# Post-norm attention and gated MLP on eight cores: row 12's late probabilities transposed by TensorE, late values by pairs of rows

**Profiler page.** How to read it: one execution, slowest core, us unless ns; L and a number is a source line. 1 busy time by engine, 2 the same in 40 slices (tenths; PEclk the granted TensorE clock), 3 DMA queues, 4 the chain that set the end, 5 groups by cost and what they waited for, 6 DMA issues and landing times.

```text
span 2526.0 us, 35956 instructions; the slowest of 8 cores (2493.7 to 2526.0 us)
## 1 busy us (share of the span) xinstructions
PE 2357.4 (93%) x11072; PEld 1069.9 (42%) x11072; DVE 1524.8 (60%) x2640; ACT 745.5 (30%) x1449; POOL 408.9 (16%) x635
## 2 busy tenths in 40 slices
PE   4877797998999999999999998999999999999998
PEld 1334443443444444444444443444444444444443
DVE  2468455876888883667773320478886777603344
ACT  3468412654666661014440000012122122100000
POOL 5767400000000000101110100001111111110000
PEclk9989898998999999999999999999999999999999
DMA  9999998989999996859997899929996666577767
GB/s 157 157 199 166 177 261 195 166 145 146 159 159 157 174 148 171 239 105 167 183 180 150 161 138 116 181 41 158 153 170 87 86 89 91 91 162 149 142 156 202
DMA packets 467242, 387.31 MB, mean 153 GB/s; under 512 B 334320, under 2 KB 362992, under 8 KB 464752
## 3 DMA queue, kind: packets, MB, share of 16 engines
q0 software_dynamic: 71280, 168.39, 44.8%
q1 hardware_dynamic: 395776, 216.63, 41.2%
HBM read 391.29 MB, written 73.40 MB: 184 GB/s over the span
## 4 chain that ended last, share of the span: by engine, by line
PE 71%; DMA 12%; issue 4%; DVE 4%; SPq 4%; ACT 2%; POOL 2%; DVEq 0%; ACTq 0%; POOLq 0%
PE SC L1194 8%; PE SA L1194 8%; PE SB L1194 6%; PE SD L1194 6%; PE SA L1249 6%; PE SD L1249 6%; PE SC L1249 6%; PE SB L1249 6%; PE SD L1133 5%; PE SC L1133 3%; PE SC L1051 3%; DMA PTo<-PGo 2%; DMA PTo<-P 2%; SPq L600 2%; DMA dw<-wd 2%
## 5 line engine op out<-in xcount | busy, mean ns | idle before, releaser
L1575 DVE TENSOR_REDUCE nmx<-SA 128x1 f32<-128x1024 f32 (+1 forms) x176 | 181.9, 1038 | 55.5 <-PE SA L1023 37.3
L1368 ACT ACTIVATE P<-SA,nmx 128x1024 bf16<-128x1024 f32 x128 | 142.6, 1114 | 154.3 <-DVE nmx L1575 153.4
L1575 DVE TENSOR_REDUCE nmx<-SB 128x1 f32<-128x384 f32 (+7 forms) x176 | 132.6, 759 | 38.7 <-PE SB L1029 37.9
L1646 DVE TENSOR_SCALAR dw<-dw 128x2048 bf16<-128x2048 bf16 x40 | 27.5, 693 | 204.1 <-DMA dw<-wd 204.1
L1533 ACT COPY zt<-SA 128x512 f32<-128x512 f32 x8 | 4.7, 586 | 475.8 <-PE SA L1249 471.7
L1133 PE MATMUL SD<-yT,uw 128*128 128x512 f16 x512 | 132.6, 385 | 0.0
L1133 PE MATMUL SD<-yT,gw 128*128 128x512 f16 x512 | 131.4, 382 | 0.2 <-issue 0.2
L930 POOL DMA_DIRECT2D a_0a<-wg x128 | 67.8, 531 | 371.7 <-PE SA L1194 196.2
L1194 PE MATMUL SA<-yT,a_0a 128*128 128x512 f16 x512 | 120.9, 379 | 0.6 <-DVE zt L1708 0.6
L1194 PE MATMUL SC<-yT,a_1a 128*128 128x512 f16 x512 | 120.9, 379 | 0.3 <-DVE zt L1708 0.3
L1194 PE MATMUL SA<-ys_m,a_0a 128*128 128x512 f16 x512 | 121.0, 379 | 0.0
(11 more groups left out here) (281 smaller groups left out, 4713.0 us busy)
## 6 DMA issues: line engine op xcount, KB each, us to landing
a_0a<-wg POOLq DMA_DIRECT2D x128, 256.0 KB, 5.4
a_1a<-wu POOLq DMA_DIRECT2D x128, 256.0 KB, 6.8
dwf<-wd POOLq DMA_DIRECT2D x43, 512.0 KB, 8.0
dw<-wd POOLq DMA_DIRECT2D x40, 512.0 KB, 13.9
z_d<-zy SPq DMA_DIRECT2D x72, 256.0 KB, 5.1
rl<-z_d SPq DMA_DIRECT2D x72, 256.0 KB, 8.4
zy<-y_d SPq DMA_DIRECT2D x64, 256.0 KB, 12.0
gw<-wg POOLq DMA_DIRECT2D x24, 512.0 KB, 6.9
```

The lines of the kernel that those rows point to most:

```text
L1368: s.activation(probs(h, i)[:, k0:k1], score_bank(st)[:, 0:k1 - k0], AF.Exp, bias=nmx[:, g % 4, c, i % 4:i % 4 + 1], accum_out=lsum[:, g % ...
L1575: v.tensor_reduce(nmx[:, g % 4, c, i % 4:i % 4 + 1], score_bank(st)[:, 0:k1 - k0], AX.X, ALU.max, negate=True).then_inc(vM, 1)
L1646: v.tensor_scalar(buf[:, :], buf[:, :], -128.0, None, ALU.add).then_inc(vWd, 1)
```

**Timings so far.**

| what | value |
|---|---|
| median of 3 runs | 2527.39 us (2519.4 to 2532.01) |
| profiled execution, its own time | 2527.92 us |
| its span on the slowest core (core 3) | 2526.0 us |
| spans of the 8 cores | 2493.7 to 2526.0 us |
| TensorE matmul busy | 2357.4 us, 93% |
| VectorE busy | 1524.8 us, 60% |
| ScalarE busy | 745.5 us, 30% |
| GpSimd busy | 408.9 us, 16% |
| software DMA queue, share of 16 engines | 44.8% |
| hardware DMA queue, share of 16 engines | 41.2% |

**Task.**

```python
# one layer, x: (8, 2048, 2048); 16 heads, 128 columns each
c_kv = x @ W_dkv;  x_dq = x @ W_dq
k_rope = rope(x @ W_kr);  q_nope = x_dq . W_qc;  q_rope = rope(x_dq . W_qr)
k_nope = c_kv . W_uk;     v = c_kv . W_uv
score = q_nope . k_nope + q_rope . k_rope        # causal, 2048 x 2048 per head
attn = softmax(score / sqrt(128))
x = layernorm(x + concat_heads(attn . v) @ W_o)
# gate, up, down: int32 weights, (w - 128) * scale; HID = 5632
x = layernorm(x + down(silu(gate(x)) * up(x)))
```

**Patch.** Row 12 of each late head no longer goes through the DMA queue. Four "turns" (4, 4, 4 and 1 blocks of 128 keys) in steps 4 to 7 of the next head multiply its blocks with the identity into PSUM bank 3, and ScalarE copies each turn into PTo. Late values are split into two pairs of rows, each key block 256 columns wide, four such parts in a step where two parts of 512 stood; the second pair waits for its own rows alone. The semaphores of some late weight slots change names and counts (not shown).

```diff
--- before.py
+++ after.py
@@ -139,6 +139,14 @@
     return same[-1] if same else -1
 
 
+def value_parts(g):
+
+    kbs = 4 * group_at(g)[1] + 4
+    if g < NG0:
+        return list(range(kbs))
+    return [(0, kb) for kb in range(kbs - 2)] + [(1, kb) for kb in range(kbs)]
+
+
 def plan_values(first, end, lag, per, gap):
 
 
...
@@ -146,9 +154,9 @@
     s = first
     for g in [g for g in range(NG) if first <= LAST[g] < end]:
         s = max(s, LAST[g] + lag)
-        kbs = 4 * group_at(g)[1] + 4
-        for kb in range(0, kbs, per):
-            follow[s] = [(g, k) for k in range(kb, min(kb + per, kbs))]
+        parts = value_parts(g)
+        for a in range(0, len(parts), per):
+            follow[s] = [(g, part) for part in parts[a:a + per]]
             s += 1
         out[g] = s
         s += gap
...
@@ -156,7 +164,7 @@
 
 
 AV0, OUT0 = plan_values(0, NS0, LAG0, 2, 0)
-AV1, OUT1 = plan_values(NS0, NSTEP, LAG1, 2, 1)
+AV1, OUT1 = plan_values(NS0, NSTEP, LAG1, 4, 1)
 END0 = OUT0[NG0 - 1] + 3
 END1 = OUT1[NG - 1] + 1
 HEAD1 = {OUT1[g]: g for g in OUT1}
...
@@ -168,6 +176,18 @@
             AHEAD, (_s - NS0 + 1) * MIXED // (NSTEP - NS0))
     else:
         UNITS[_s] = UNITS[_s - 1] + 6
+
+
+BY_PE = 12
+TURNS = [range(b, min(b + 4, BY_PE + 1)) for b in range(0, BY_PE + 1, 4)]
+TURN_AT = 4
+
+
+def turn_of(s):
+
+
+    h, f = divmod(s - NS0 - 16 - TURN_AT, 16)
+    return (h, f) if 0 <= h < NH and f < len(TURNS) else None
 
 
 NTH = sum(u % 4 == 1 for u in range(UNITS[END1 - 1] // 16))
...
@@ -423,14 +443,17 @@
                 return SP4[i // 2][:, (i % 2) * 512:(i % 2) * 512 + 512]
             return SP4[(2, 0, 1, 2)[i - 4]]
 
+        turn_bank = BK[3]
+
         def value_bank(g):
             return BK[6 + g % 2] if g < NG0 else BK[4]
 
 
 
 
-        pP, pS, pO, pV, pW, pU, pC, pD = (
-            sem(n) for n in ("pP", "pS", "pO", "pV", "pW", "pU", "pC", "pD"))
+        pP, pS, pO, pQ, pV, pW, pU, pC, pD = (
+            sem(n) for n in ("pP", "pS", "pO", "pQ", "pV", "pW", "pU", "pC", "pD"))
+        pX, aX = sem("pX"), sem("aX")
 
 
 
...
@@ -593,10 +612,13 @@
 
                 h, j = group_at(g)
                 for i in range(4 * j, 4 * j + 4):
+                    if g >= NG0 + 2 and i % 4 == 0:
+                        q.wait_ge(pQ, g - NG0 - 1)
+                    if i == BY_PE:
+                        continue
                     q.wait_ge(gN, 4 * g + i % 4 + 1)
-                    if i % 4 == 0:
-                        if g >= NG0 + 2:
-                            q.wait_ge(pO, g - 1)
+                    if g >= NG0 + 2 and i % 4 == 2:
+                        q.wait_ge(pO, g - 1)
                     q.dma_start_transpose(
                         probs_t(g)[:, 0:i + 1, (i % 4) * 128:(i % 4) * 128 + 128],
                         probs(h, i)[:, :]).then_inc(dT1[i - 8], 16)
...
@@ -877,7 +899,8 @@
                     for i in range(4):
                         g.wait_ge(dT1[i], 16 * NH)
                 elif n < 5:
-                    for i in range(4, 8):
+                    g.wait_ge(pX, len(TURNS) * NH)
+                    for i in range(5, 8):
                         g.wait_ge(dT1[i], 16 * NH)
                 elif n < 6:
                     g.wait_ge(pO, NG - 1)
...
@@ -1008,6 +1031,8 @@
                 SC = score_bank(s)
                 k0, k1 = chunk_keys(i, c)
                 late = s >= NS0
+                if late and h > 0 and (i, c) == (BY_PE, 1):
+                    t.wait_ge(aX, len(TURNS) * h)
                 if late and i == 8 and c == 0:
                     t.wait_ge(dH1[h % 2], 48 * (h // 2 + 1))
                 if late and s < NS0 + 2:
...
@@ -1032,39 +1057,65 @@
 
             def values(g, kb):
                 h, j = group_at(g)
-                late = g >= NG0
                 if kb == 0:
-                    if late:
-                        wait_row_transposed(t, g, h + 1)
+                    wait_group_transposed(t, g, h // NPG[j] + 1)
+                    if g == 0:
+                        t.wait_ge(dCn, 64)
+                    if g >= 2:
+                        t.wait_ge(vO, g - 1)
+                r0 = max(0, kb - 4 * j)
+                for r, n in ((0, 2), (1, 1), (2, 2), (3, 1)):
+                    if r < r0 or (r % 2 == 1 and r > r0):
+                        continue
+                    step = 4 * j + r + 1
+                    at0 = 4 * j * r + r * (r + 1) // 2 + kb
+                    m = t.matmul(
+                        value_bank(g)[:, r * 128:(r + n) * 128], cN[:, kb, :],
+                        PT[j, h % 2][:, at0:at0 + step * (n - 1) + 1:step, :],
+                        start=kb == 0 and r == 0, stop=kb == 4 * j + 3)
+                if kb == 4 * j + 3:
+                    m.then_inc(pO, 1)
+
+            def pair_values(g, pair, kb):
+
+
+                h, j = group_at(g)
+                r, end = 2 * pair, 4 * j + 2 * pair + 1
+                if kb == 0:
+                    if 4 * j + r == BY_PE:
+                        t.wait_ge(aX, len(TURNS) * (h + 1))
+                    else:
+                        t.wait_ge(dT1[4 * (j - 2) + r], 16 * (h + 1))
+                    t.wait_ge(dT1[4 * (j - 2) + r + 1], 16 * (h + 1))
+                    if pair == 0:
                         if g == NG0:
                             t.wait_ge(vX, 32)
                         else:
                             t.wait_ge(aO, g - NG0)
-                    else:
-                        wait_row_transposed(t, g, h // NPG[j] + 1)
-                        if g == 0:
-                            t.wait_ge(dCn, 64)
-                        if g >= 2:
-                            t.wait_ge(vO, g - 1)
-                r0 = max(0, kb - 4 * j)
-                if late:
-                    m = t.matmul(value_bank(g)[:, r0 * 128:512], cN[:, kb, :],
-                                 probs_t(g)[:, kb, r0 * 128:512],
-                                 start=kb == 0, stop=kb == 4 * j + 3)
-                else:
-
-
-                    for r, n in ((0, 2), (1, 1), (2, 2), (3, 1)):
-                        if r < r0 or (r % 2 == 1 and r > r0):
-                            continue
-                        step = 4 * j + r + 1
-                        at0 = 4 * j * r + r * (r + 1) // 2 + kb
-                        m = t.matmul(
-                            value_bank(g)[:, r * 128:(r + n) * 128], cN[:, kb, :],
-                            PT[j, h % 2][:, at0:at0 + step * (n - 1) + 1:step, :],
-                            start=kb == 0 and r == 0, stop=kb == 4 * j + 3)
-                if kb == 4 * j + 3:
-                    m.then_inc(pO, 1)
+                a = (r + (kb == end)) * 128
+                b = (r + 2) * 128
+                m = t.matmul(value_bank(g)[:, a:b], cN[:, kb, :],
+                             probs_t(g)[:, kb, a:b],
+                             start=pair == 0 and kb == 0,
+                             stop=pair == 1 and kb == end)
+                if kb == end:
+                    m.then_inc(pO if pair else pQ, 1)
+
+            def turn_row(h, f):
+
+
+                g = NG0 + 2 * h + 1
+                if f == 0:
+                    t.wait_ge(gN, 4 * g + 1)
+                    t.wait_ge(aE, NS0 + 16 * h + 16)
+                n = len(TURNS) * h + f
+                if n > 0:
+                    t.wait_ge(aX, n)
+                for kb in TURNS[f]:
+                    m = t.matmul(turn_bank[:, kb % 4 * 128:kb % 4 * 128 + 128],
+                                 P1[BY_PE][:, kb * 128:(kb + 1) * 128], idb[:, :],
+                                 start=kb == TURNS[f][0], stop=kb == TURNS[f][-1])
+                m.then_inc(pX, 1)
 
             def head_values(g):
 
...
@@ -1293,8 +1344,10 @@
             for s in range(NS0, END1):
                 if s < NSTEP:
                     scores(s)
-                for g, kb in AV1.get(s, ()):
-                    values(g, kb)
+                if turn_of(s):
+                    turn_row(*turn_of(s))
+                for g, (pair, kb) in AV1.get(s, ()):
+                    pair_values(g, pair, kb)
                 for n in range(UNITS[s - 1], UNITS[s]):
                     if n == UNITS[s - 1] + 3 and s in HEAD1:
                         head_values(HEAD1[s])
...
@@ -1358,7 +1411,9 @@
                 if c == 0 and st < NS0 and i % 4 == 0 and h >= NPG[i // 4]:
                     n = NPG[i // 4]
                     s.wait_ge(dT0[i // 4, h % n], 16 * (h // n))
-                if c == 0 and st >= NS0 and h >= 1:
+                if c == 0 and st >= NS0 and h >= 1 and i == BY_PE:
+                    s.wait_ge(pX, len(TURNS) * h)
+                elif c == 0 and st >= NS0 and h >= 1:
                     s.wait_ge(dT1[i - 8], 16 * h)
                 if st >= NS0 and h == 0 and i == 12 and c == 0:
                     s.wait_ge(dYb[0], 64)
...
@@ -1373,6 +1428,14 @@
                     s.wait_ge(vF, 5 * (g - NG0) + 2)
```

(22 more changed lines are left out.)

**Forecast.** The prediction took TensorE to set the time in the late rows' stage. Transposes 11 us, plus stalls 45, less 8 coming back, less 25 saved, gave +23 us, so 2549 us, range 2505 to 2582.

**Outcome.** The kernel now needs 1.8% more time.

The changed kernel is slower. The medians are 2599.35 us (4 runs, 2572.61 to 2838.21) against 2529.7 us (4 runs, 2519.4 to 2639.06); some executions of either kernel were slowed by a lower clock on one die, so the ratio is taken from the undisturbed ones: 1.0182, 95% interval 1.0136 to 1.0227, about 46 us. The profiled execution took 2572.61 us, its slowest core (core 6) spans 2570.7 us, the 8 cores 2546.1 to 2570.7 us.

What follows compares the result with a forecast made beforehand.

Steps and rivals of the forecast that it cites:

- The term of the stall: TensorE waits at the second and fourth turn for ScalarE's copy behind an exponential: about 3 us per head, 15 heads, 45 us.
- 8 that were to come back: Some 8 us of the 45 us stall were to return because later score waits of TensorE shrink.
- The transposes, 11 us: Added TensorE work: 13 transposes of 128 columns per head, 0.053 us each, 208 of them, 11 us.
- The saving of 25 us: Late values' DMA waits for rows 12 to 15, 16.2 us, and some 8 us of slower clock, nearly all saved.
- TensorE is busy 96 to 98%: In the late rows' stage TensorE sets the time; what it can't fill are waits in its own instruction order.
- The way to the other side: Stalls mostly absorbed, half a microsecond per head left: 2521 us, or 2510; faster by over 0.5% had chance 0.2.
- That pairs leave the cost of the products alone: Splitting late values into pairs of rows leaves their columns as they are; no time was added for it.

**Why the prediction held, and where its sum was off.**

The prediction was 2549 us with a range of 2505 to 2582, slower with a chance of 0.55. The profiled execution took 2572.6 us and the ratio is 1.0182: slower, in the range, but by 46 us where 23 were forecast.

- **The main cause is TensorE's wait at the turns.** (A "turn" is up to four blocks of row 12 transposed by TensorE into one PSUM bank, which ScalarE must copy out before the next turn. "The late steps" is the time from the first to the last product of the units in bank SD, the median of 8 cores: 557.8 us before, 603.9 us after.) The prediction said that each turn waits for the copy of the turn before, that ScalarE makes this copy behind the exponential of its step, and that TensorE so stands at the second and fourth turn. This is what happened: 31 waits, 48 us on every core, one of 1.54 and one of 1.08 us in the head that the timeline shows, where 1.5 twice were forecast. With the turn moved to the end of its step, and nothing else changed, the late steps took 553.7 us and not 603.9, and the whole kernel 1.0014 times the time before. With ScalarE's copy put ahead of its exponential they took 558.7 us.
- **The term of the stall, 45 us less 8 that were to come back, was sized too low.** Moving the turn to the end of its step gives back 50.2 us. The recorded waits at the turns fell by 42 of them (47.9 to 5.7 us). Each wait costs more than its record says: the last product before the second turn starts at 713.35 and has 128 columns, and its record ends 0.22 us later, yet the next product could have started 0.055 us after it, as products behind such a one do elsewhere in this timeline (0.05 to 0.06 us). TensorE lost 715.10 - 713.40 = 1.70 us there, not 1.54, and 1.25 for 1.08 at the fourth turn. 31 such differences of 0.165 us are 5 us, an estimate from these two stops, and 4 us for the 23 waits that the move removed. The Trainium skill, Perfetto Trace Analysis, Tensor Engine Instruction, says that TensorE's end times are computed from the instruction's size and a memory delay and are no measurement; this trace agrees, by that surplus of 0.165 us. Of the 8 us only some 3 came back: the scores' waits for exponentials in these steps fell from 10.7 to 12.0 us by core to 7.9 to 10.8, and those for the copy of a head's values by 0.3 to 1.2 us.
- **What the stalls do to the clock was put at nothing.** The sum counted a slower clock for the DMA waits that go, and none for the new waits. Core 4 of the changed kernel waits for no DMA in these steps, and its clock fell at a turn:

```profile
928.62 0.58 PE L1115 MATMUL SB<-idb,P 128*128 128x128 bf16 x4 [2.59 <-ACT PTo L1437]
```

```profile
890.00:940.00 50.00, 44.18 (x249) 23.33 (x250) 32.40 (x60) 26.63 (x58) 1.58 (x3) 0.93 0.68 130
929.00:930.00 1.00, 1.00 (x7) 0.72 (x6) 0.26 (x1) 0.75 (x3) 0.00 (x0) 0.50 1.13 156
```

Behind the wait of 2.59 us the granted clock (third figure from the end) is 0.50, which is 1.2 GHz of 2.4, and the four products take 0.58 us, not 0.38. Over eleven windows of 50 us, from 440 to 990 us, this costs the cores 3.0 to 5.5 us (median 4.8; an estimate, with a window at 0.93 counted as 3.5 us lost). With the turns at the end of their steps six of the eight cores have 1.00 in all eleven windows. So 42 us of recorded waits, 4 that the records miss and 5 of clock account for the 50.2 us within 1 us.
- **The transposes, 11 us, were about right.** Four blocks of 128 columns have records of 0.38 us in all, of which one alone has 0.22, so they start (0.38 - 0.22) / 3 = 0.053 us apart, 11 us for 208. With the turns at the end of their steps the late steps took 553.7 us, with row 12 by DMA, no turns and values in pairs 541.5 us: 12 us. 5.7 of them are eight waits that were left at the turns; against that, the waits for exponentials and for the copy of a head's values are some 4 us shorter than with the pairs alone. So about 10 us are left for the transposes, an estimate. The Trainium skill, TensorE: Matmul & The Clock Gate, Part 4: PE-mode transpose, gives about 275 ns for a 128x128 transpose inside a kernel. These here are ordinary products with the identity, with records of 219 ns in the median (216 to 311); what they cost in a row is the 0.053 us between starts, and for the sum the trace decides.
- **The saving of 25 us was sized too high.** It was read from core 3, whose late steps, with 562.8 us, were 5 us above the median of the cores. With row 12 by DMA again, no turns and the values in pairs, the late steps are 16 us shorter in the median (557.8 to 541.5) and 22 us on core 3 (to 540.6). In the medians of the cores some 10 us of it are waits for transposes (11.1 to 1.4 us for PTo), and some 6 us the clock, estimated as above (5.8 us lost before, nothing on six of the eight cores with pairs). With the turns that clock gain is lost again. That TensorE is busy 96 to 98% of the late steps holds on core 3 from 650 to 950 us (95 to 98%); from 500 to 650 us it is 87 to 94%, and that is where its DMA waits and its slow clock lie.
- **The two sizes missed to the same side.** By the medians all turns together cost 603.9 - 541.5 = 62.4 us, where 11 + 45 - 8 = 48 were forecast, and 62.4 - 16.3 = 46, where 48 - 25 = 23 were. The time lies in the range because the range was wide.
- **The way to the other side**, that VectorE and ScalarE catch up and the stalls are absorbed, did not happen. TensorE has the most work in these steps, and of what it loses at the turns only the 3 us above came back.
- **That pairs leave the cost of the products alone** was right: 256 columns wide and twice as many, with the turns left out, the late steps were shorter than before. That the whole kernel gets faster by the pairs alone is not shown, with a ratio of 0.9969 and an interval of 0.9931 to 1.0008.

**What to carry to other kernels.**

Moving a transfer from a queue onto engines that run in order turns its latency into a place in two programs. Write down, for each step, when the producer wants its bank back and what stands ahead of the copy on the other engine. Here the place of one short group of products was worth 50 us, four times the work that was added. And test the halves of a change apart: the saving half and the costly half stood in one diff.

**What the runs showed of the hardware.**

- The recorded idle time of TensorE falls short by about 0.165 us for a wait behind a product of 128 columns (1.70 us lost for 1.54 recorded, 1.25 for 1.08, from two stops of one head).
- Short stops of TensorE can cost clock. In the changed kernel each core has 31 of up to 2.7 us, and each has one to four of its eleven windows of 50 us below 1.00 (0.93 to 0.99). On core 4, with no DMA wait in these steps, the granted clock was 0.50 behind a stop of 2.59 us, and 1.00 in ten of the eleven windows: most stops, of 1.1 to 1.5 us, left it alone. With eight stops at the turns in place of 31, six of the eight cores stayed at 1.00 throughout. In the kernel before, core 3, with 16.2 us of DMA waits, one of them of 5.7 us, has 0.93, 0.97 and 0.90 in three windows.
- With the change the late steps took the same time on all 8 cores within 2 us (602.9 to 604.8), while they varied by 14 us before. The waits for a DMA differ from core to core (6.8 to 21.7 us for PTo before), the waits at the turns do not (47.8 to 48.0 us).
